# SyncE's threshold loads one tile ahead, and a tile's highest node without padding, in a graph network's scatter-add stages

**Profiler page.** One profiled execution on the slowest core, in us unless ns is written; L12 is line 12 of the kernel. 1 busy time (PEld: TensorE's weight loads), 2 busy tenths in 40 slices (PEclk: granted clock), 3 DMA queues, 4 the chain that ended last, 5 costly groups with the idle time before them and its releaser, 6 DMA issues. The chain is left out here.

```text
span 4691.3 us, 66134 instructions
## 1 busy us (share of the span) xinstructions
PE 3082.2 (66%) x15675; PEld 2467.7 (53%) x15675; DVE 2642.8 (56%) x8845; ACT 1636.9 (35%) x3704; POOL 3161.0 (67%) x2785
## 2 busy tenths in 40 slices
PE   0137666666565499999766556457776777548886
PEld 0136565444444266666544334256666666447775
DVE  9987776544444288883433333134444444588886
ACT  3349887433333122221222111145545555300000
POOL 0056776777777776663787777777777777337776
PEclk9989998888888688888888888755555555579998
DMA  1038997344444499998434444323333333224443
GB/s 37 0 120 272 311 313 249 35 47 68 65 68 62 84 301 312 352 353 291 45 34 55 63 67 64 38 84 103 104 105 101 106 106 102 66 87 154 154 154 110
DMA packets 345407, 614.87 MB, mean 131 GB/s; under 512 B 63039, under 2 KB 168118, under 8 KB 344886
## 3 DMA queue, kind: packets, MB, share of 16 engines
q0 software_dynamic: 177856, 181.84, 22.2%
q1 hardware_dynamic: 135030, 345.64, 21.5%
q10 hardware_dynamic: 32256, 84.42, 5.3%
HBM read 344.53 MB, written 267.12 MB: 130 GB/s over the span
## 5 line engine op out<-in xcount | busy, mean ns | idle before, releaser
L1348 PE MATMUL ps<-e_Sw,e_hid 128*128 128x512 f32 (+3 forms) x1600 | 650.1, 564 | 534.3 <-ACT e_hid L1315 265.1
L1399 POOL DMA_INDIRECT s_xin<-out,s_gidx x784 | 750.3, 957 | 247.9 <-issue 225.5
L1348 PEld LDWEIGHTS ps<-e_Sw,e_hid 128*128 128x128 f32 x1600 | 370.4, 243 | 816.4 <-ACT e_hid L1315 289.1
L1253 POOL DMA_INDIRECT out<-e_msg,put_i x398 | 626.1, 1573 | 175.7 <-issue 160.0
L1253 POOL DMA_INDIRECT y_scratch<-e_msg,put_i x398 | 618.4, 1554 | 174.8 <-issue 150.7
L1289 DVE TENSOR_SCALAR e_Sw<-ps,key_a,w_a 128x512 f32<-128x512 f32 (+3 forms) x800 | 433.0, 603 | 483.4 <-PE ps L1340 483.4
L1606 POOL DMA_INDIRECT out<-g_msg,g_pidx x392 | 384.8, 982 | 250.4 <-DVE g_msg L1646 134.6
L1328 ACT ACTIVATE e_msg<-ps 128x512 f32<-128x512 f32 x200 | 119.4, 597 | 1051.1 <-DMA out<-e_msg,put_i 606.5
L1431 DVE TENSOR_TENSOR s_hid<-s_xin,bias_bc 128x1024 f32<-128x1024 f32 x98 | 120.8, 1233 | 511.8 <-DMA s_xin<-out,s_gidx 511.8
L1475 PE MATMUL ps<-ident,s_hid 128*128 128x128 f32 x784 | 192.7, 427 | 277.2 <-ACT s_hid L912 277.2
L1483 PE MATMUL ps<-wg,s_hidT 128*128 128x128 f32 x784 | 305.4, 493 | 67.3 <-ACT s_hidT L1456 67.3
(11 more groups left out here) (296 smaller groups left out, 6753.6 us busy)
## 6 DMA issues: line engine op xcount, KB each, us to landing
d_xin<-in_x SPq DMA_DIRECT2D x98, 512.0 KB
y_scratch<-d_yo SPq DMA_DIRECT2D x98, 512.0 KB
d_xin<-y_scratch SPq DMA_DIRECT2D x98, 512.0 KB, 8.1
d_rin<-in_x SPq DMA_DIRECT2D x98, 512.0 KB, 6.3
out<-d_yo ACTq DMA_DIRECT2D x98, 512.0 KB, 7.4
spool_scratch<-d_grow SPq DMA_DIRECT2D x126, 256.0 KB, 7.2
e_back<-spool_scratch ACTq DMA_DIRECT2D x126, 256.0 KB, 2.7
o_scratch<-s_xin SPq DMA_DIRECT2D x98, 256.0 KB, 2.0
```

Source lines behind the costliest of these rows:

```text
L1253: nc.gpsimd.indirect_dma_start(target, bass.IndirectOffsetOnAxis(ap=put_i[:, t:t + 1], axis=0), msg[b % RING][:, t % U, :], None, compute_ ...
L1348: mm = nc.tensor.matmul(ps[2 + s % 2][:, u * P:GRP], hid[s % 2][:, u, :], Sw[s % 2][:, u, u * P:GRP], start=u == 0, stop=u == U - 1)
L1399: nc.gpsimd.indirect_dma_start(xin[s][:, side * U + u, :], None, rows, bass.IndirectOffsetOnAxis(ap=gidx[s][:, side, u:u + 1], axis=0)).th ...
```

**Starting point.**

| what | before |
|---|---|
| median of 3 runs | 4706.53 us (4684.19 to 4722.95) |
| profiled execution, its own time | 4693.09 us |
| its span | 4691.3 us |
| GpSimd busy | 3161.0 us (67%) |
| TensorE busy | 3082.2 us (66%) |
| VectorE busy | 2642.8 us (56%) |
| ScalarE busy | 1636.9 us (35%) |
| granted TensorE clock, mean | 0.783 |

**Reference program.**

```python
def _rgcn_conv(x, W, root, bias, src, dst, etype):
    R, N = (W.shape[0], x.shape[0])
    xW = jnp.einsum('ni,rio->rno', x, W)
    msgs = xW[etype, src]
    seg = etype * N + dst
    agg = jax.ops.segment_sum(msgs, seg, num_segments=R * N)
    cnt = jax.ops.segment_sum(jnp.ones_like(seg, dtype=x.dtype), seg, num_segments=R * N)
    agg = agg / jnp.maximum(cnt, 1.0)[:, None]
    agg = agg.reshape(R, N, -1).sum(axis=0)
    return agg + x @ root + bias

h = jnp.maximum(_layernorm(x, axis=-1), 0.0)
x = x + _L0_gnn_ref(h, ...)      # two _rgcn_conv layers, ReLU between
h = jnp.maximum(_layernorm(x, axis=-1), 0.0)
x = x + _L1_gnn_ref(h, ...)      # attention over the same edges
```

**Change tried.** SyncE loads the two thresholds of tile t+1 at the head of iteration t, ahead of the waits of tile t. In `dst_order` a tile's highest node was its last edge's, padding included; now VectorE masks all 128x512 keys to node numbers, sets those not below N to 0, and takes the maximum of each tile, and TensorE transposes these maxima in place of the last edges' keys. VectorE's wait on a source's arrival goes through `after`, which waits only for a value above 0.

```diff
--- before.py
+++ after.py
@@ -649,7 +649,8 @@
         keyi, node = tb("keyi", [P, TA], i32), tb("node", [P, TA])
         t1, t2 = tb("t1", [P, TA]), tb("t2", [P, TA])
         put_a = tb("put_a", [P, TA])
-        hi_i, hi, meet = tb("hi_i", [1, TA], i32), tb("hi", [1, TA]), tb("meet", [1, TA])
+        hi, meet = tb("hi", [1, TA]), tb("meet", [1, TA])
+        node_i, real, top = tb("node_i", [P, FREE], i32), tb("real", [P, FREE]), tb("top", [P, U])
         wa_tmp = tb("wa_tmp", [P, H, 2, F])
         relf, reli = tb("relf", [1, GA, U]), tb("reli", [1, TA], i32)
         same, over = tb("same", [1, GA, U]), tb("over", [1, GA, 1])
@@ -675,18 +676,22 @@
             link(v.tensor_scalar(keyi[:, :], keyi[:, :], NODE_PAD, None, ALU.bitwise_and))
             link(v.tensor_copy(node[:, :], keyi[:, :]))
             put_rows(nc, link, node, lead_a, dump, t1, t2, put_a, TA, w_a)
-            v.tensor_copy(put_i[:, :], put_a[:, :]).then_inc(asked, 1)
+            v.tensor_copy(put_i[:, :], put_a[:, :])
+            link(v.tensor_copy(node_i[:, :], K[0][:, :]))
+            link(v.tensor_scalar(node_i[:, :], node_i[:, :], NODE_PAD, None, ALU.bitwise_and))
+            link(v.tensor_copy(tot_a[:, 0, :], node_i[:, :]))
+            link(v.tensor_scalar(real[:, :], tot_a[:, 0, :], float(N), None, ALU.is_lt))
+            link(v.tensor_tensor(real[:, :], real[:, :], tot_a[:, 0, :], ALU.mult))
+            v.tensor_reduce(top[:, :], real[:, :].rearrange("p (c e) -> p c e", c=U), AX.X, ALU.max).then_inc(asked, 1)
             yield
             dve.wait_ge(turned, 8)
             v.tensor_copy(over[:, :, 0], bank_k[0:1, 0:GA])
-            link(v.tensor_copy(hi_i[:, :].rearrange("o (g u) -> o u g", u=U),
-                               bank_v[0:1, :].rearrange("o (u g) -> o u g", u=U)[:, :, 0:GA]))
+            v.tensor_copy(hi[:, :].rearrange("o (g u) -> o u g", u=U),
+                          bank_v[0:1, :].rearrange("o (u g) -> o u g", u=U)[:, :, 0:GA])
             rel = relf[:, :, :].rearrange("o g u -> o (g u)")
             gate = same[:, :, :].rearrange("o g u -> o (g u)")
             v.tensor_copy(count[:, :, :], count_i[:, :, :])
-            v.tensor_copy(reli[:, :], key_a[0:1, :])
-            link(v.tensor_scalar(hi_i[:, :], hi_i[:, :], NODE_PAD, None, ALU.bitwise_and))
-            v.tensor_copy(hi[:, :], hi_i[:, :])
+            link(v.tensor_copy(reli[:, :], key_a[0:1, :]))
             link(v.tensor_scalar(reli[:, :], reli[:, :], KSHIFT, None, ALU.logical_shift_right))
             link(v.tensor_copy(rel, reli[:, :]))
             link(v.tensor_scalar(rel, rel, float(R - 1), None, ALU.min))
@@ -720,7 +725,7 @@
             pe.wait_ge(asked, 8)
             nc.tensor.transpose(bank_k[:, 0:P], up_a[:, 0:P], ident[:, :])
             for c in range(U):
-                last = nc.tensor.transpose(bank_v[0:1, c * P:(c + 1) * P], K[0][:, (c + 1) * P - 1:(c + 1) * P], ident[:, :])
+                last = nc.tensor.transpose(bank_v[0:1, c * P:(c + 1) * P], top[:, c:c + 1], ident[:, :])
             last.then_inc(turned, 1)
             yield
 
@@ -1234,14 +1239,19 @@
             def _(sp):
                 for m in range(FLIGHT):
                     sp.wait_ge(put[m], landed_by(0, m))
+                def least_before(t):
+                    return [sp.value_load(gate_a[0:1, n, t:t + 1], min_val=16, max_val=16 * (TILES + 1)) for n in range(min(t, FLIGHT - 1))]
+
+                least = least_before(0)
                 for t in range(TILES):
+                    least_next = least_before(t + 1) if t + 1 < TILES else []
                     if t >= FLIGHT:
                         sp.wait_ge(put[t % FLIGHT], landed_by(t - FLIGHT + 1, t % FLIGHT))
-                    least = [sp.value_load(gate_a[0:1, n, t:t + 1], min_val=16, max_val=16 * (TILES + 1)) for n in range(min(t, FLIGHT - 1))]
                     for n in range(len(least)):
                         sp.wait_ge(put[(t - 1 - n) % FLIGHT], least[n])
                         sp.sem_inc(passed_gate, 1)
                     sp.sem_inc(cleared, 1)
+                    least = least_next
 
             @block.gpsimd
             def _(pool):
@@ -1271,7 +1281,7 @@
                     j, s = b // RING, b % RING
                     of, landed = source(b)
                     if landed is not None:
-                        dve.wait_ge(*landed)
+                        after(dve, *landed)
                     if b == late[0]:
                         for m in range(FLIGHT):
                             dve.wait_ge(put[m], landed_by(0, m))
```

**Outcome.** Run time went down by 1.2%.

| | before | after |
|---|---|---|
| median | 4695.36 us (4681.72 to 4722.95, 4 runs) | 4642.53 us (4641.19 to 4646.6, 4 runs) |
| ratio, 95% interval | | 0.988, 0.9848 to 0.9912 |
| span of the profiled execution | 4691.3 us | 4639.4 us |
| granted TensorE clock, mean | 0.783 | 0.781 |
| first to last scatter-add, first edge stage | 791.3 us | 758.9 us |

A forecast was written before the change was run, and what follows sets the result against it. It took GpSimd's scatter-adds to set the pace of the two edge stages. From 4706.5 us it took 19 for the loads and added 2 for the reduction: about 4690 us, range 4660 to 4714.

The forecast's parts named there:

- what bounds the stage: Both edge stages: GpSimd's scatter-adds set the pace, 1.86 us apart back to back, 1.55 plus an idle 0.30.
- where the loads act: Edge stages: the threshold loads lie behind the landing only at tiles whose third predecessor landed late, up to 5.6 us after issue.
- the gaps near 2.7 us: Edge stages: true conflicts, a scatter waiting for the landing just before it, 3.3 us plus some 0.9; the change leaves them.
- the size of the gain: Edge stages: a third to a half of the small excess comes back, 15 to 22 us.
- the small excess: GpSimd's idle above the floor at late-landing tiles: about 8 us in 145 gaps read, some 45 us over both stages.
- this inference from the floor: Edge stages: most gaps are at the idle floor of 0.30 us, so the threshold loads are not long.
- the mask does nothing here: Gates: padding in the highest node changes nothing, standing in a relation's last tile while a gate needs the relation to rise.
- the added reduction: First dense stage: six full-width VectorE operations, about 0.45 us each, less three short ones: 2 to 3 us, mostly hidden.
- The slower case: The added chain holds up the first dense stage and landings slip, costing scatters more than gained: about 4725 us, chance 0.04.

**Why the prediction missed the size: the loads had used up almost all of the slack.**

**The main cause.** SyncE releases a tile's scatter-add (`cleared`) only when the scatter-add three tiles back has landed. Two threshold loads on SyncE stood behind that wait and took 1.15 us of the way from one landing to the release of the tile three on (1.31 us before, 0.16 after), and that way had almost no slack. Taking them off it shortened the two edge stages by 61.8 us in the profiles, and the kernel from 4695.36 to 4642.53 us. With the loads ahead and nothing else changed the kernel took 4652.56 against 4702.77 us (ratio 0.9907, 0.9874 to 0.9941); with the mask alone 4697.26 us (0.999, 0.9966 to 1.0015).

**Right: what bounds the stage and where the loads act.** GpSimd issues scatter-adds 1.86 us apart when nothing holds it (1.55 us each and an idle floor of 0.30), so a tile and the one three on are 5.58 us apart. The prediction said that only gaps with a late third landing have the loads behind them, and that the gaps near 2.7 us are true conflicts, waits for the landing of the tile just ahead, and stay. At the eight tiles of each stage whose gate is set, the idle time above the floor was 39.1 us before and 38.2 after; in all other gaps it went from 72.6 to 8.6 us. One gap of that size was no conflict: the 2.92 us before tile 113 of the first stage, where no gate is set, followed a landing that took 4.76 us. They were 0.97 us after the change, and 2.43 us with the loads ahead alone.

**Wrong: the size of the gain, and why.** The prediction reasoned that most gaps are at the floor of 0.30 us, so the loads are short, and that a third to a half of the small excess, 15 to 22 us, would come back; 64.0 us came back. In the total it forecast some 17 us less, and 52.8 us were measured. The step that failed is this inference from the floor: it held the landing alone, 5.6 us at most, against the 5.58 us between a tile and the one three on, and left out what follows a landing. Most gaps at the floor show only that the whole way fits, not that one piece of it is short. The pieces, from the records before: 3.3 us to land, 1.31 to `cleared`, at least 0.77 from there to the next scatter-add, 5.38 of the 5.58.

With 0.2 us of slack, a landing only a little later than usual becomes a gap: 159 landings took more than 3.5 us, and beside the conflicts 142 gaps were late (over 0.05 us above the floor). Each load took 0.57 us until the next could start (0.27 for the load, the rest for register work, a bounds check and the steps between). After the change the way is 4.23 us and the slack 1.35, and most late landings fit: 172 still took more than 3.5 us, but only 9 more than 4.65, and 142 late gaps became 14. So nearly nine tenths of the excess came back. With only one of the loads moved ahead landing to release was 0.72 us, the slack 0.79, and 33 late gaps were left (4661.78 us): the gain follows the delay against the slack.

The durations could have been had before: SyncE's loads are in the trace of the kernel before. They do not count as busy, so the page and the timelines showed no row for them, and the prediction sized the term from the gaps in their place. The Trainium skill's page "DMA: Bandwidth & Descriptors", in the section "Latency and other measured facts", puts a floor of about 600 ns on a tensor_load. The trace comes near it only in the time from one load's start to the next's, 0.57 us; the load's own record is shorter, 0.27 us.

**Wrong, smaller: the sum of the small excess.** It was put at 45 us from the 145 gaps at the head of the first edge stage; over all gaps it was 72.6 us, 3.8 of them in two long gaps that the prediction had not put among the small ones (the 2.92 us above, and one of 1.48 us that ended with ScalarE). The later gaps are later on average, and the second stage, of which no gap was read, held 37.3 of it.

**Right: the mask does nothing here.** The highest node can set a gate only where the relation rises at the tile, and padding stands in a relation's last tile. Counted from the inputs the same eight gates are set either way, none of them through a rise. With the mask alone 137 late gaps stood where 142 had been. One gate is set by padding all the same, through the test for a node that crosses the border of two groups: that of tile 396, where both sides are padding. It held 2.3 to 2.4 us above the floor in each stage, before and after.

**Right: the added reduction is small.** Its six operations in the first dense stage (start, duration):

```profile
333.01 0.41 DVE L680 CAST n_node_i<-K_a 128x512 int32<-128x512 f32 x1
333.46 0.43 DVE L681 TENSOR_SCALAR n_node_i<-n_node_i 128x512 int32<-128x512 int32 x1
333.92 0.57 DVE L682 CAST n_tot_a<-n_node_i 128x512 f32<-128x512 int32 x1
334.52 0.48 DVE L683 TENSOR_SCALAR n_real<-n_tot_a 128x512 f32<-128x512 f32 x1
335.03 0.69 DVE L684 TENSOR_TENSOR n_real<-n_real,n_tot_a 128x512 f32<-128x512 f32 x1
335.76 0.69 DVE L685 TENSOR_REDUCE n_top<-n_real 128x4 f32<-128x512 f32 x1
```

They span 3.4 us, 0.57 us each, a little more than the 0.45 us each that was assumed. The first scatter-add starts at 817.3 and 821.9 us in the two profiles with the mask, and at 811.7 to 816.6 in the four without; whether these few microseconds are the mask's is open, since the total with the mask alone does not differ from before. The slower case that the prediction named, landings that slip, did not come: the median landing was 3.3 us before and after.

**Open.** The whole change has a ratio of 0.988, the loads ahead alone 0.9907, each against its own runs of the kernel before. The intervals overlap, and nothing in the edge stages differs between the two (idle 285.6 and 284.5 us).

**What to carry to other kernels.**

When one engine releases the work of another, add up the whole way from landing to next start (landing, every instruction of the releasing engine behind its wait, dispatch) and hold it against the period times the number in flight. A gap at its floor says that this sum fits, not by how much; size each piece from its own record, above all pieces that the page does not count as busy. Values that are known early belong in registers ahead of the wait that orders them, and a load that was ahead needed no further removal here.

**What was not expected of the hardware.**

A register load on SyncE is 0.27 us in its record but occupied 0.57 us of the engine's sequence, and it carried the semaphore wait written ahead of it, so that a landing's wait appears at the load's line. From `cleared` to the start of a scatter-add GpSimd took at least 0.77 us, even where it had nothing else to do. In most late gaps of the kernel before it took 0.77 to 0.80 us, in some up to 2.15, as before tile 113 of the first stage (2.13); what these few waited for is open.
